# State products ahead of the last turns, other ScalarE order, 20 + 12 shared tiles, Toeplitz loads after all states

### What is the reference?

```python
# x: (2, 2048, 128); layernorm, S4D mixer, residual; layernorm, mixture of experts, residual
u = swapaxes(layernorm(x) @ in_W.T + in_b, 1, 2)
dtA = (-exp(log_A_real) + 1j * A_imag) * exp(log_dt)[:, None]
k = 2 * einsum('hn,hnl->hl', C * (exp(dtA) - 1) / A, exp(dtA[:, :, None] * arange(L))).real
y = gelu(causal_conv(u, k) + u * D_skip)          # L = 2048
a, g = split(glu_W @ y + glu_b, 2)
x = x + layernorm(x) + (a * sigmoid(g)) @ out_W.T + out_b
h = layernorm(x)
gates = softmax(h @ router_w); top 2 of 14 experts, normalised
ffn(e) = silu(rmsnorm(h) * rms_w[e] @ w1[e]) @ w2[e]     # 128 -> 256 -> 128
x = x + h-part of routed experts + both shared experts    # 14 routed, 2 shared
```

### What does the change do?

TensorE makes the states of groups 2 and 3 before the turns and impulses of those groups, and starts the third group of Toeplitz products only when VectorE has weighed part of the second half of the states. All Toeplitz loads wait for the last states, and their buffers move. The block-diagonal tile has its own memory, zeroed by VectorE at the start instead of by ScalarE. ScalarE's evictions and residual scalings change order, two activation tables are loaded by a small instruction ahead of their use, the scaling of the shared and routed weights is transposed later, and 20 shared tiles run ahead of the loop, two in each turn. The impulse product has 8 columns in place of 32.

```diff
-    SH_FIRST, SH_LOOP = 14, 3
+    SH_FIRST, SH_LOOP = 20, 2
@@ buffers
-        s_bd = area[:, 8192:12288].rearrange("p (q e c) -> p q e c", q=NPAIR, e=2)
+        s_bd = sb("s_bd", [P, NPAIR, 2, NT])
-                for h_ in (xn_flat, area[:, 0:4096], area[:, 4096:8192], v1_flat[:, 4096:8192])]
+                for h_ in (area[:, 8192:12288], xn_flat, area[:, 0:4096], area[:, 4096:8192])]
-        cbig = sb("cbig", [P, NPAIR, 32])
+        cbig = sb("cbig", [P, NPAIR, 8])
@@ sync
+            sp.wait_ge(b_ps, NG)
             for g in range(NG):
                 if g == 0:
+                    sp.wait_ge(v1_dve, 4)
+                elif g == 1:
                     sp.wait_ge(mag_ready, NG)
                     sp.wait_ge(abb_used, NG)
-                elif g < 3:
+                else:
                     sp.wait_ge(v1_dve, 2 * NG)
-                else:
-                    sp.wait_ge(b_ps, NG)
-                    sp.wait_ge(v2_ps, 16)
                 sp.wait_ge(kp_out[g], 16)
...
-            sp.wait_ge(t0_ps, NG)
+            sp.wait_ge(v2_ps, 16)
             sp.dma_start(w1_sb[:, 0:E], w1.rearrange("e p m -> p e m")).then_inc(ew_in, 16)
@@ vector
+            v.memset(s_bd[:], 0.0).then_inc(sbd_zero, 1)
             dve.wait_ge(w_in, 48)
@@ scalar
             act.wait_ge(const_ready, 1)
-            act.wait_ge(ab_ready, 1)
-            a.activation(mag128[:], ab[:, 0, :], ACT.Exp, scale=float(P))
             act.wait_ge(wT_ps, 1)
...
             for i in range(2):
                 evict_xnT(i)
+            act.wait_ge(ab_ready, 1)
+            a.activation(mag128[:], ab[:, 0, :], ACT.Exp, scale=float(P))
...
             evict_states(0)
             evict_v2(0)
             sines(2)
+            evict_states(1)
             act.wait_ge(dskip_in, 64)
+            act.wait_ge(ksb_zero, 1)
             evict_k(0)
-            evict_states(1)
             evict_v2(1)
             sines(3)
+            evict_states(2)
             evict_k(1)
-            evict_states(2)
             evict_v2(2)
+            evict_v2(3)
             evict_k(2)
-            evict_v2(3)
             evict_k(3)
-
-            act.wait_ge(v1_dve, 4)
-            a.copy(area[:, 8192:12288], zero[:].broadcast_to([P, 4096])).then_inc(sbd_zero, 1)
-            act.wait_ge(sbd_zero, 1)
...
             act.wait_ge(scaled, 1)
-            add_norm(0, NT // 2)
+            add_norm(0, 14)
+            act.wait_ge(sbd_zero, 1)
...
-            add_norm(NT // 2, NT).then_inc(x0_ready, 1)
+            add_norm(14, 28)
...
             last.then_inc(sbd_act, 1)
+            add_norm(28, NT).then_inc(x0_ready, 1)
+            a.activation(spare[:], zero[:], ACT.Gelu)
...
                 a.copy(y_tiles(i), bank[i][:].rearrange("p (x k c) -> p c x k", x=4, k=4)).then_inc(y_ready, 1)
+            a.activation(spare[:], zero[:], ACT.Exp)
@@ tensor
             for c in range(4):
                 last = tr(bank[4][:, P * c:P * c + P], wnat[:, c, :], ident[:])
-            pe.wait_ge(rms_in, 48)
-            tr(bank[5][:, 0:EA], rmsn[:], ident[0:EA, 0:EA]).then_inc(wT_ps, 1)
+            last.then_inc(wT_ps, 1)
...
-            for g in range(NG):
+            for g in range(2):
                 states(g)
                 turn_tables(g)
                 impulse(g)
+            states(2)
+            states(3)
+            for g in range(2, NG):
                 turn_tables(g)
                 impulse(g)
...
             for g in range(NG):
+                if g == 2:
+                    pe.wait_ge(mul_ready, B + 1)
                 pe.wait_ge(hank_in[g], 64)
```

More of the change, by code:

```diff
@@ L148, in build_kernel @@
         zero = sb("zero", [P, 1])
+        spare = sb("spare", [P, 1])
         inb_bc = sb("inb_bc", [P, D])
@@ L173, in build_kernel @@
         den = sb("den", [P, N])
-        t = [sb(f"t{i}", [P, N]) for i in range(8)]
+        tbuf = sb("tbuf", [P, 8, N])
+        t = [tbuf[:, i, :] for i in range(8)]
+        vars2, root0, roott, roots = [tbuf[:, 2 * i:2 * i + 2, :].rearrange("p z n -> p (z n)")
+                                      .rearrange("p (c k i) -> p c k i", c=CH, k=2) for i in range(4)]
         q1 = sb("q1", [P, 4, N])
@@ L177, in build_kernel @@
         lw = sb("lw", [P, 6, NX])
-        cbig = sb("cbig", [P, NPAIR, 32])
-        ksb = sb("ksb", [P, NG, 256])
+        cbig = sb("cbig", [P, NPAIR, 8])
+        ksb = xnT[:].rearrange("p z m -> p (z m)").rearrange("p (g m) -> p g m", g=NG)
         stats = sb("stats", [P, NT, 6])
@@ L184, in build_kernel @@
         rstdr = sb("rstdr", [P, NT])
[L185 to L188, removed]
         shift = sb("shift", [P, CH, 4])
@@ L196, in build_kernel @@
         rs1p = sb("rs1p", [P, NT])
[L198 to L202, removed]
+        cbig_flat = cbig[:].rearrange("p q m -> p (q m)")
+        upper, ones = cbig_flat[:, 0:P], cbig_flat[:, P:2 * P]
+        iota_e, region = cbig_flat[:, 256:256 + E], cbig_flat[:, 272:272 + E]
+        blk = cbig_flat[:, 288:288 + LOADS]
         xinit = sb("xinit", [P, ROW])
         rw = sb("rw", [P, E])
-        rmsn = sb("rmsn", [EA, P])
+        rmsn = st[0:EA, 1, 24:28, :].rearrange("p x c -> p (x c)")
         rmsT = sb("rmsT", [P, EA])
@@ L212, in build_kernel @@
         e14 = [sb(f"e14_{i}", [P, E]) for i in range(4)]
-        pos = sb("pos", [P, 2, NT], U32)
+        pos = area[:, 12824:12888].bitcast(U32).rearrange("p (k i) -> p k i", k=2)
         etab = sb("etab", [P, NBLK + STEP], U32)
@@ L265, in build_kernel @@
         cbig_ready = sem("cbig_ready")
-        cbig_zero = sem("cbig_zero")
+        ksb_zero = sem("ksb_zero")
         k_ps = sem("k_ps")
@@ L472, in _ @@
             g_.memset(xinit[:, D:D + 1].bitcast(U32), NOWHERE).then_inc(xinit_ready, 1)
-            g_.memset(cbig[:], 0.0).then_inc(cbig_zero, 1)
-            g_.memset(ksb[:], 0.0).then_inc(const_ready, 1)
+            link(g_.memset(cbig[:], 0.0))
+            g_.engine_nop().then_inc(const_ready, 1)
             tt, ts = g_.tensor_tensor, g_.tensor_scalar
@@ L525, in _ @@
             g_.engine_nop().then_inc(q_ready, 1)
-            link(g_.memset(ones[:], 1.0))
-            link(g_.affine_select(out=upper[:], in_=ones[:], compare_op=ALU.is_gt, fill=0.0,
+            pool.wait_ge(u_ps, 8)
+            g_.memset(ksb, 0.0).then_inc(ksb_zero, 1)
+            pool.wait_ge(k_ps, NG)
+            link(g_.memset(ones, 1.0))
+            link(g_.affine_select(out=upper, in_=ones, compare_op=ALU.is_gt, fill=0.0,
                                   base=0, pattern=[[1, P]], channel_multiplier=-1))
-            g_.iota(iota_e[:], pattern=[[1, E]], base=0, channel_multiplier=0, allow_small_or_imprecise_dtypes=True)
-            g_.iota(region[:], pattern=[[RB * P, E]], base=0, channel_multiplier=0,
+            g_.iota(iota_e, pattern=[[1, E]], base=0, channel_multiplier=0, allow_small_or_imprecise_dtypes=True)
+            g_.iota(region, pattern=[[RB * P, E]], base=0, channel_multiplier=0,
                     allow_small_or_imprecise_dtypes=True)
-            g_.iota(blk[:], pattern=[[1, LOADS]], base=0, channel_multiplier=0,
+            g_.iota(blk, pattern=[[1, LOADS]], base=0, channel_multiplier=0,
                     allow_small_or_imprecise_dtypes=True).then_inc(iota_ready, 1)
@@ L696, in _ @@
             dve.wait_ge(q_ps, 1)
-            dve.wait_ge(cbig_zero, 1)
             for e in range(2):
                 dst = cbig[64 * e:64 * e + 64].rearrange("p (b i) m -> p b (i m)", i=4)
-                last = v.tensor_copy(dst[:, :, e:e + 34 * 3 + 1:34],
+                last = v.tensor_copy(dst[:, :, e:e + 10 * 3 + 1:10],
                                      bank[7][0:64, e:P:2].rearrange("p (b i) -> p b i", i=4))
@@ L803, in chunk_step @@
                     chosen = which[:, :, 0:2].rearrange("p i k -> p k i").unsqueeze(3).broadcast_to([P, 2, TILES, E])
-                    a = done(v.tensor_tensor(oh, iota_e[:].unsqueeze(1).unsqueeze(1).broadcast_to([P, 2, TILES, E]), chosen,
+                    a = done(v.tensor_tensor(oh, iota_e.unsqueeze(1).unsqueeze(1).broadcast_to([P, 2, TILES, E]), chosen,
                                              ALU.is_equal))
@@ L990, in _ @@
             a.activation(wT[:, 3], bank[4][:, 3 * P:4 * P], ACT.Copy, scale=0.5).then_inc(wT_ready, 1)
-            a.copy(rmsT[:], bank[5][:, 0:EA]).then_inc(rms_ready, 1)
             def magnitude(g):
@@ L1040, in _ @@
             a.copy(lw[:, 4:6, :], turned[:, :, 1]).then_inc(lw_act, 1)
+            a.copy(rmsT[:], bank[6][:, P:P + EA]).then_inc(rms_ready, 1)
             evict_states(0)
@@ L1221, in project_in @@
                     pe.wait_ge(wT_ready, 1)
-                    pe.wait_ge(rms_ready, 1)
                 if i >= 6:
@@ L1245, in turn_tables @@
                     if i == 2:
-                        pe.wait_ge(lw_act, 1)
+                        pe.wait_ge(rms_ready, 1)
                     for q in range(4):
@@ L1261, in impulse @@
                         p = PG * g + 4 * b + i
```

(17 more changed lines are left out.)

### What did one profiled run look like?

One profiled execution on the slowest core, in us unless ns is written; L12 is line 12 of the kernel. 1 busy time (PEld: TensorE's weight loads), 2 busy tenths in 40 slices (PEclk: granted clock), 3 DMA queues, 4 the chain that ended last, 5 costly groups with the idle time before them and its releaser, 6 DMA issues.

```text
span 441.4 us, 9428 instructions
## 1 busy us (share of the span) xinstructions
PE 284.3 (64%) x2771; PEld 257.0 (58%) x2771; DVE 229.6 (52%) x926; ACT 182.7 (41%) x430; POOL 175.7 (40%) x232
## 2 busy tenths in 40 slices
PE   0955648438856764344543899798796988979600
PEld 0955647327534543334533898687696978878600
DVE  5999726990167565365653112454344443535436
ACT  1575734995458544443200234333342423334300
POOL 4790000006200665566777001555445463545510
PEclk9976968756999666785555699999999898989955
DMA  7830377959000111111112122232222222223169
GB/s 173 293 153 1 94 194 203 287 150 278 1 0 3 36 43 36 37 43 48 49 45 64 51 56 49 58 80 55 75 53 67 65 62 66 69 52 79 33 244 326
DMA packets 54574, 41.65 MB, mean 94 GB/s; under 512 B 6247, under 2 KB 50940, under 8 KB 54032
## 3 DMA queue, kind: packets, MB, share of 16 engines
q1 hardware_dynamic: 47552, 29.77, 24.1%
q0 software_dynamic: 4544, 8.47, 6.0%
q10 hardware_dynamic: 2448, 3.03, 2.1%
HBM read 29.14 MB, written 13.02 MB: 96 GB/s over the span
## 4 chain that ended last, share of the span: by engine, by line
PE 47%; DVE 16%; another core or an unknown queue 14%; ACT 12%; issue 6%; DMA 3%; ACTq 1%; POOL 0%; POOLq 0%; DVEq 0%; SPq 0%
PE bank L1436 9%; PE bank L1399 7%; PE bank L1444 7%; PE bank L1406 5%; PE bank L1347 3%; ACT x_sb L1062 3%; PE bank L1429 3%; PE bank L1306 2%; PE bank L1215 2%; DVE u L673 2%; PE bank L1249 2%; ACT area L1073 2%; PE bank L1237 1%; DMA rw<-in_L_ffn_router_w 1%
## 5 line engine op out<-in xcount | busy, mean ns | idle before, releaser
L564 POOL DMA_INDIRECT y_dram<-area,ybi x78 | 76.2, 976 | 103.1 <-DVE area L938 82.5
L558 POOL DMA_INDIRECT xs_dram<-area,pos x64 | 64.2, 1003 | 60.4 <-issue 45.6
L1436 PE MATMUL bank<-area,v 128*128 128x128 f32 x320 | 52.4, 289 | 21.8 <-ACT area L1168 21.3
L1436 PEld LDWEIGHTS bank<-area,v 128*128 128x128 f32 x320 | 43.8, 199 | 25.8 <-ACT area L1168 23.0
L923 DVE COPY v<-v 128x512 f32 x83 | 37.3, 450 | 30.9 <-issue 30.3
L1399 PE MATMUL bank<-v 128*128 (+1 forms) x256 | 42.6, 320 | 15.4 <-issue 9.1
L1168 ACT COPY area<-bank 128x128 f32<-128x128 f32 x81 | 21.6, 268 | 70.9 <-PE bank L1429 47.2
L1444 PE MATMUL bank<-v,area 128*128 128x128 f32 x312 | 49.9, 284 | 0.4
L1399 PEld LDWEIGHTS bank<-v 128*128 128x128 f32 x256 | 38.1, 228 | 16.6 <-issue 9.7
L1444 PEld LDWEIGHTS bank<-v,area 128*128 128x128 f32 x312 | 42.7, 199 | 1.1 <-issue 0.9
L1173 ACT ACTIVATE area<-bank 128x256 f32<-128x256 f32 x80 | 31.0, 387 | 24.4 <-PE bank L1436 20.1
(11 more groups left out here) (271 smaller groups left out, 549.5 us busy)
## 6 DMA issues: line engine op xcount, KB each, us to landing
area<-xs_dram SPq DMA_DIRECT2D x84, 65.0 KB, 1.2
area<-kp_dram SPq DMA_DIRECT2D x8, 512.0 KB, 6.7
x_sb<-in_L_attn_x SPq DMA_DIRECT2D x4, 512.0 KB, 7.8
area<-ab_dram SPq DMA_DIRECT2D x2, 1024.0 KB, 6.0
xn<-ab_dram SPq DMA_DIRECT2D x2, 1024.0 KB, 10.8
xn<-kp_dram SPq DMA_DIRECT2D x4, 512.0 KB, 6.4
v<-kp_dram SPq DMA_DIRECT2D x4, 512.0 KB, 6.5
area<-y_dram SPq DMA_DIRECT2D x4, 512.0 KB, 8.0
```

Source lines behind the costliest of these rows:

```text
L558: pool.indirect_dma_start(out=xs_dram.ap(), out_offset=bass.IndirectOffsetOnAxis(ap=pos[:, k, i:i + 1], axis=0), in_=hx[:, i, k, :], in_of ...
L564: pool.indirect_dma_start(out=y_dram.ap(), out_offset=bass.IndirectOffsetOnAxis(ap=ybi[:, z:z + 1].bitcast(U32), axis=0), in_=yb[:, z, :], ...
L1436: last = mm(bank[2 + z % 2][:, P * c:P * c + P], wc[:, z % STEP, 1, P * c:P * c + P], xsT[:, z % 3], start=True, stop=True)
```

### What were the times without the change?

| | |
|---|---|
| median of 3 runs | 439.97 us (439.36 to 445.47) |
| profiled execution, its span | 443.17 us, 441.4 us |
| TensorE busy | 284.3 us (64%) |
| VectorE busy | 229.6 us (52%) |
| ScalarE busy | 182.7 us (41%) |
| mean granted TensorE clock | 0.818 |
| chain that ended last | TensorE 47%, VectorE 16%, unknown queue 14%, ScalarE 12% |
| stretch 38 to 75 us: TensorE, VectorE, ScalarE busy | 24.4, 22.6, 16.9 us |
| stretch 75 to 101 us: the same | 10.9, 23.5, 25.7 us |
| activation table loads on ScalarE at L1087 and L1129 | 1.28 us each |

### Did it help?

Run time went up by 1.7%.

The changed kernel takes 450.11 us (median of 10 runs, 447.17 to 452.24) against 443.21 us (439.36 to 446.17) for the kernel before on the same chip. The ratio is 1.017, with an interval of 1.0126 to 1.0214: by the medians 6.9 us slower, by the ratio 7.5. The profiled execution took 447.91 us, with a span of 446.1 us (441.4 before, so 4.7 us longer).

What follows compares the result with a forecast made beforehand. Around the change it took a chain as the bound: state products, VectorE's recurrence and copies, then TensorE's read, with Toeplitz transfers becoming the later branch. 6.5 + 1.5 + 1.5 - 0.7, about 9 us, gave 431.0 us, between 424 and 439.

Steps and rivals of the forecast that it cites:

- the balance of the six tiles: Shared tiles: six more before the loop cost 11.4 us, the loop loses 10.7 us; a wash, perhaps 1 us lost.
- The forecast's own rival: Loop turns set by restarts, six tiles bring back nothing, late Toeplitz loads eat the head start: 448 us; no chance given.
- States first: Last state products before the recurrence: it opens near 60.5 us instead of 69.28, about 9 us earlier.
- The Toeplitz loads as the later branch: Before the state read: loads from about 60 us land near 91, so the read starts 6 to 7 us earlier, not 9.
- The read itself: State read, 5.39 us for 48 products: may gain 1 to 2 us from a TensorE busy just before.
- The sum of the front: Gains ahead of the loop: 6.5 us from the read's earlier start, 1.5 its length, 1.5 table loads and first transposes.
- table loads and the first transposes: Two table loads of 1.28 us and the late start of the first transposes leave the path: 1 to 2 us.

### Why was the prediction wrong?

Forecast were 431.0 us (424 to 439), 9 us faster than the 439.97 us before; measured were 450.11 us, outside the range and on the other side, 6.9 us above the kernel before on its chip.

**The main cause is the split of the shared experts' tiles.** It moves six tiles of 32 from the loop over the routed blocks to the stage before it. With the split alone put back to 14 and three a turn, the changed kernel took 434.28 us, 9.05 us less than the kernel before (ratio 0.9755 to 0.9892); the new split alone in the kernel before made it 11.3 us slower (1.0187 to 1.0318). The six tiles are paid for in front: that stage grew by 11.6 us with the split alone, by 8.7 us in the changed kernel against the kernel before, and by 11.8 to 18.6 us in three pairs with the new order that differ in the split only. And the loop returned nothing: its 78 blocks took 145.5 us before and 146.4 us after.

**The step that failed** is the balance of the six tiles, 11.4 us more in front and 6 x 2 x 0.89 = 10.7 us less in the loop, called a wash. It took products that stand in the chain of waits as time that their removal gives back. In the loop TensorE was indeed busy 7.4 us less (114.6 us instead of 122.0), but idle 8.3 us more. The idle time stands beside holds, stretches of up to 4.5 us in which TensorE's semaphore signals reach ScalarE and VectorE late (up to 3.7 us in the one that was followed): ScalarE's waits without a named engine grew from 22.3 us in five to 40.4 us in ten. The holds hang on GpSimd's scatter of finished rows. With that scatter left out of the loop they were gone, TensorE had practically no idle time, the 78 blocks took 99.1 us, and then the six tiles were worth 10.3 us (99.1 against 109.4), almost the 10.7 us of the forecast. By what path the scatter does it is open, and so is why the new split has more holds. With all twelve loop tiles left out the loop was 13.4 us shorter, of the 21.3 us that their products last, so a part of the products does lie on the path.

The front half of the balance was short as well: even without the scatter the kernel with the new split took 401.0 us against 394.1 with the old one (single runs), since the stage in front took 14.0 us more.

The forecast's own rival, turns set by their restarts with tiles that bring back nothing, is close to what happened and put the time at 448 us. It had no chance of its own: 448 us is 1.8% above 439.97, so the 6 chances in 100 for "slower by over 2%" don't cover it. The "unknown queue" with 14% of the chain before was the sign that was passed over; through the 78 blocks it held 16.5% of the chain before and 27.7% after.

**The distance between tiles** was not in the forecast. Two tiles a turn stand six blocks apart instead of four. Put four apart in the changed kernel, they gave back about 4.7 us (445.45 us; 140.4 us for the 78 blocks), with ScalarE's unnamed waits back at 22.1 us. That is close to the 4.6 us by which the change's loss exceeds, by the medians, the sum of its two parts (-9.05 and +11.3 us). But by the ratios that excess is not clear of the noise, and the kernel before with the new split had distance six too, with a loop of 143.6 us, so that the parts' sum fails for this reason is argued, not shown.

**States first: right.** The state products of the last two groups were put ahead so that VectorE's recurrence can open earlier. It opened at 61.21 us instead of 69.28, 8.1 us earlier, where 9 were forecast.

**The Toeplitz loads as the later branch: right in kind, mis-sized.** Forecast were loads from 60 us that land near 91 us, and a state read 6 to 7 us earlier. They were issued from 61.20 us on and ran without a gap at about the assumed 300 GB/s, but the last one, issued at 86.75 us, landed 6.89 us later, near 93.6 us, and the last products started at 93.69 us. So 1.2 us of the delay is the later start; what the stores of the last two impulse responses, made in the same stretch, cost the loads was not isolated. The read came 3.9 us earlier (1.3 to 6.6 us in the eight profiled executions with the new order).

**The read itself: right.** It was forecast to gain 1 to 2 us from a TensorE that was busy just before, and took 3.92 us instead of 5.39. The granted clock over it was 0.71, against 0.50 before, the lower of TensorE's two levels (1.2 and 2.4 GHz); TensorE came to it straight from 3.6 us of Toeplitz products, where before it had been idle for 6.63 us.

**The sum of the front: the number met, the path not shown.** Forecast were 6.5 us from the state read, 1.5 from its length and 1.5 from table loads and the first transposes, 9.5 in all. All but the split is worth 9.05 us by the medians (7.8 by the ratio), but not where the forecast has it. At the first shared product the eight executions with the new order are 0.8 to 7.8 us earlier, 3.5 on the mean, and from the start of the read to that product the changed kernel took 117.4 us instead of 118.5, so that little of the last 3 us is seen there. With the split put back, the profiled execution (431.34 us, the fastest of four) was 0.8 us earlier at that mark and gained 9.9 us in the stage behind it, where the last scatter of rows to the experts started at 236.7 instead of 240.7 us and ScalarE's waits without a named engine fell from 24.1 to 8.5 us. Those waits don't set the stage's length alone: with 20 tiles in front they were anything from 5.9 to 24.1 us, and the stage took 61.5 to 65.7 us. That the sum came out is luck as far as these runs show.

### What carries over to other kernels?

Work that stands in a loop with unexplained waits may be nearly free where it is, and cost its full price where it is moved to, as here; before moving it out, ask what ends the waits around it, and whether the turn would be shorter without it. A product in the chain of waits is worth its length only if the next releaser would come earlier too: a loop whose chain has a share of "unknown" each turn is not priced by its products alone. The quick test is the kernel with the work put back (one line here), and the loop without the suspected holder.

### What did the runs show of the hardware?

- With GpSimd's indirect scatter in the loop, other engines' signals come late. In the changed kernel TensorE's signals for work recorded from 319.13 to 320.14 us arrived from 322.82 to 322.98 us, 35 to 60 ns apart, and SyncE's longest steps took 0.70 us where most took 0.05 to 0.15. Without the scatter no such wait was left, TensorE was busy 20.0 of 20 us in the loop's middle, against 14.3 with it, and the kernel took 401.0 us where the kernel before took 448.95. Which part of the scatter does it is open. The Trainium skill ("Perfetto Trace Analysis", section "Summary: the profiler window per engine type") says that for TensorE the recorded end is an estimate and the propagation of the semaphore is hidden from the profile. This trace agrees: only the semaphore events show the lateness, by up to 3.7 us; the rows show an idle engine and "remote".
- TensorE stalled after the 80th of 128 state products in both kernels, 4.81 us with the Toeplitz loads running and 1.81 us with none running (the row at 56.72 us). The page's instruction queue moved 17 packets of 0.28 MB in all, about 16 KB each. The Trainium skill ("Runtime: NRT & Kernel Launch", section "Instruction fetch mechanics") says that a sequencer fetches its instructions in blocks of 16 KiB over a DMA queue of its own and that crossing a block is mostly hidden. The size agrees with the packets; "mostly hidden" doesn't, if this is the cause, which no run here isolated.
